# Two self attentions: the order of transposes and scores on TensorE

## The chip, the cores and the metric

The kernel runs on one core of a Trainium2 chip. A core has five engines with queues of their own: TensorE (PE in the profile; PEld is its weight load), VectorE (DVE), ScalarE (ACT), GpSimd (POOL) and SyncE (SP, which here issues DMAs). They meet only at semaphores. The metric is device time in microseconds of one execution; the time of a kernel is the median of several.

## What is computed

A decoder layer pair on x of 16 batch rows of 128 tokens with 256 features: six blocks, each `x = layernorm(x + block(x))`. The change touches the first and the fourth, which are self attentions with 16 heads of 16 features:

```python
x = _layernorm(x + _L0_attn_ref(x, wq, bq, wk, bk, wv, bv, wo, bo))   # causal, with biases
x = _layernorm(x + _L0_xattn_ref(ctx, ctx, x, ssm_kernel, D, 8))      # convolution
x = _layernorm(x + _L0_ffn_ref(x, ...))                               # mixture of experts
x = _layernorm(x + _L1_attn_ref(x, Wq, Wk, Wv, Wo))                   # no mask, no biases
...
scores = einsum('bhqd,bhkd->bhqk', q, k) * scale
attn   = softmax(scores)          # with the causal mask in the first
out    = einsum('bhqk,bhkd->bhqd', attn, v) @ wo.T + bo
```

## The kernel before

`attention_stage` is called twice, as a0 (line 2317: biases, causal mask, result handed on transposed to the convolution, and beside it the quantisation of the twelve blocks of expert weights of the next stage) and as a1 (line 2343: none of these). All 16 batch rows go through one software pipeline of periods, which `periods` (line 105) peels at both ends and runs as a loop of two periods in between. Every engine has a function `period` with its share of the work in a fixed order, written by hand. Row k's scores are made in period k; in the same period row k-1 has its probabilities transposed, multiplied with the values and put through the output projection, and row k+1 has its input transposed and projected.

Per row, with the lines of the profile:

- `x_transposed` (L371): TensorE turns the row of x (two transposes); it waits for the row's DMA (`xs_in`) and for `v_in`, as the bank also holds the values of the row before. ScalarE's `x_in` (L491) copies it to SBUF.
- `project` (L382) makes queries and keys in the PSUM bank `ps_qk`; ScalarE's `queries` (L498, L501) and VectorE's `keys` (L577, L580; they wait for `q_in`) read it. `project_values` (L388) and VectorE's `values_in` (L593, L595) follow.
- `scores` (L403): 16 small matmuls for 16 heads, after all exponentials of the row before (`p_ready`), since all scores lie in one set of four banks. In a0 four matmuls put the mask there first (L396).
- `row_max` (L601): VectorE takes the maxima in two halves. `exps` (L510): ScalarE takes the exponentials in four groups of four heads, groups 0 and 1 from the first half of the maxima; `queries` and `sums_in` (L524) of other rows stand between groups 1 and 2.
- `probs_transposed` (L412): four transposes for each group, groups 0 and 2 into the bank `ps_pT`, 1 and 3 into `ps_qk`, the projections' bank. Groups 2 and 3 wait until ScalarE has copied group 0 or 1 (`probs_in`, L519).
- `values` (L425), `sums_transposed` (L433), VectorE's `divide` (L613), `output` (L439 with the bias in a0, L441), VectorE's `result` (L618 and on), which ends with the row's layer norm, for which GpSimd takes the root (L695). In a0 `result_transposed` (L450) turns it for the convolution.

ScalarE's period is: `x_in(k+1)`, the copies of the four groups of k-1, exponentials 0 and 1 of k, `queries(k+1)`, `sums_in(k-1)`, exponentials 2 and 3. VectorE's is: `reciprocals(k-1)` (L607), `row_max(k)`, in a0 the scales of a block of weights, `keys(k+1)`, `divide(k-1)`, `values_in(k+1)`, in a0 the rounding of that block, `result(k-1)`. In a0 blocks of weights are handled in periods 2 to 13. SyncE loads row b of x as soon as row b-1 is transposed (L337), in a0 in turn with the blocks of weights (L342), and behind the last row what the next stage needs (L63).

TensorE's period before the change is the text of `period` in the diff below, with its minus lines.

Of the kernel before, what the change touches and what calls it, by code (L numbers as in the profile page):

```python
# [15 lines left out]
NB = 16  # L16
# [125 lines left out]
def count(value):  # L142

    return max(value, 0) if isinstance(value, int) else value
# [124 lines left out]
def attention_stage(nc, g, name, w, biases, causal, to_conv, ahead, mxw=None):  # L269
# [5 lines left out]
    with ExitStack() as ctx:  # L275
# [35 lines left out]
        qk_done, v_done, q_in, k_in, v_in = sem("qk_done"), sem("v_done"), sem("q_in"), sem("k_in"), sem("v_in")  # L311
# [19 lines left out]
        with nc.Block() as block:  # L331
# [31 lines left out]
            def _(pe):  # L363
# [3 lines left out]
                def x_transposed(b):  # L367
                    pe.wait_ge(xs_in, 16 * b + 16)
                    pe.wait_ge(v_in, b)
                    for c in range(KC):  # L370
                        m = nc.tensor.transpose(ps_xv[:, 0, c * P:(c + 1) * P], xs[:, c * P:(c + 1) * P], ident[:])  # L371
                    m.then_inc(xT_done, 1)

                def project(b):
                    pe.wait_ge(xT_in, b + 1)
                    pe.wait_ge(q_in, b)
                    pe.wait_ge(k_in, b)
                    pe.wait_ge(pT_in, count(PG * (b - 1)))
                    for i, k in enumerate(("wq", "wk")):
                        for mc in range(KC):  # L380
                            for kc in range(KC):
                                m = nc.tensor.matmul(ps_qk[:, i, mc, :], w[k][:, kc, mc * P:(mc + 1) * P],  # L382
                                                     xT[:, kc, :], start=kc == 0, stop=kc == KC - 1)
                    m.then_inc(qk_done, 1)

                def project_values(b):
                    for kc in range(KC):
                        m = nc.tensor.matmul(ps_xv[:, 1, :], xT[:, kc, :], w["wv"][:, kc, :],  # L388
                                             start=kc == 0, stop=kc == KC - 1)
                    m.then_inc(v_done, 1)  # L390

                def scores(b):
                    pe.wait_ge(p_ready, count(PG * b))
                    if causal:
                        for r in range(4):
                            nc.tensor.matmul(ps_s[:, r, :, :], g["ident_b"][:], mask[:], start=True, stop=False)  # L396
                    pe.wait_ge(q_in, b + 1)
                    pe.wait_ge(k_in, b + 1)

                    for c in range(KC):  # L400
                        for r in range(4):
                            rows = slice(32 * r, 32 * r + 32)
                            m = nc.tensor.matmul(ps_s[:, r, 2 * c:2 * c + 2, :], qT[rows, c, :],  # L403
                                                 kM[rows, c, :, :], start=not causal, stop=not causal or c == KC - 1)
                    m.then_inc(s_done, 1)

                def probs_transposed(b, i):
                    pe.wait_ge(p_ready, b * PG + i + 1)
                    if i >= 2:
                        pe.wait_ge(pT_in, count(b * PG + i - 1))  # L410
                    for e in range(4):
                        m = nc.tensor.transpose(pT_bank[i % 2][:, e, :], prob[:, 4 * GROUPS[i] + e, :], ident[:])  # L412
                    m.then_inc(pT_done, 1)

                def values(b, u, c):
                    if c == 0:
                        pe.wait_ge(v_in, b + 1)
                        if to_conv:
                            pe.wait_ge(nT_in, count(b - 1))
                        pe.wait_ge(y_read, b)  # L420
                    pe.wait_ge(pT_in, b * PG + 3 + c)
                    for e in range(2):
                        for t in range(4):
                            h = 8 * c + 2 * t + e
                            m = nc.tensor.matmul(ps_o[32 * t:32 * t + 32, 0, c, :], vz[u][:, h, :], probT[:, h, :],  # L425
                                                 start=e == 0, stop=e == 1)
                    if c == KC - 1:
                        m.then_inc(pv_done, 1)

                def sums_transposed(b):  # L430
                    pe.wait_ge(spread_ready, b + 1)
                    for c in range(KC):
                        m = nc.tensor.transpose(ps_o[:, 1, c, :], spread[:, 8 * c:8 * c + 8, :].rearrange("p h d -> p (h d)"), ident[:])  # L433
                    m.then_inc(rT_done, 1)

                def output(b):
                    pe.wait_ge(o_ready, b + 1)
                    if biases:
                        nc.tensor.matmul(ps_y[:, 0, :], ones_row[0:1, :], bo[0:1, :], start=True, stop=False)  # L439
                    for c in range(KC):  # L440
                        m = nc.tensor.matmul(ps_y[:, 0, :], oT[:, c, :], w["wo"][:, c, :],  # L441
                                             start=c == 0 and not biases, stop=c == KC - 1)
                    m.then_inc(y_done, 1)

                def result_transposed(b, u):
                    pe.wait_ge(xn_ready, b + 1)
                    pe.wait_ge(nT_in, b)
                    pe.wait_ge(y_read, min(b + 2, NB) if isinstance(b, int) else b + 2)
                    for c in range(KC):
                        m = nc.tensor.transpose(ps_o[:, 1, c, :], xn[u][:, c * P:(c + 1) * P], ident[:])  # L450
                    m.then_inc(nT_done, 1)

                def period(k, u, has):
                    if has(0):
                        scores(k)
                    if has(1):
                        x_transposed(k + 1)
                    if has(-1):
                        probs_transposed(k - 1, 0)
                        probs_transposed(k - 1, 1)  # L460
                    if has(-3) and to_conv:
                        result_transposed(k - 3, 1 - u)
                    if has(-1):
                        probs_transposed(k - 1, 2)
                        probs_transposed(k - 1, 3)
                        values(k - 1, 1 - u, 0)
                    if has(1):
                        project(k + 1)
                    if has(-1):
                        values(k - 1, 1 - u, 1)  # L470
                        sums_transposed(k - 1)
                    if has(1):
                        project_values(k + 1)
                    if has(-1):
                        output(k - 1)

                x_transposed(0)
                project(0)
                project_values(0)
                periods(pe, period, *span)  # L480

            @block.scalar
# [1935 lines left out]
```

## Time and profile before

| | us |
|---|---|
| median of 3 runs | 2020.06 (2018.81 to 2023.79) |
| the profiled execution | 2011.0 |
| its span, first to last instruction | 2009.2 |
| a0 in it | 16.3 to 270.6 |
| a1 in it | 686.5 to 880.2 |

The profile is one execution on the hardware. Times in a timeline are from its first instruction. A line of a timeline gives start, duration, engine, source line, instruction, the tile written and the tiles read, how many instructions were merged into the line, and in brackets how long the engine was idle before and what ended that. The list by line sums such lines over the span. The table of stretches gives each engine's busy time in a stretch, the granted TensorE clock as a share of the full one, and the DMA traffic.

### The profile page before, as it was taken

What the parts mean: (1) busy time and instruction counts of PE and PEld (TensorE: products, weight loads), DVE (VectorE), ACT (ScalarE), POOL (GpSimd) and SP (SyncE); (2) the same over time, 40 slices, a digit from 0 to 9 for tenths busy, and PEclk for the clock granted to TensorE, in tenths of its full rate; (3) what the DMA queues carried; (4) which work ended last, traced back from release to release, by engine and by line L of the source; (5) the groups of instructions that cost most, each with busy time, mean ns of one, the idle gap of its engine ahead of it and who ended that gap; (6) DMA issues with size and microseconds to landing.
All of it is one profiled execution on the core that took longest, in us unless ns stands there. A gap on an engine that the chain in (4) does not pass through costs nothing. (4 is left out here: it accounts for less than half of the span.)

```text
span 2009.2 us, 29801 instructions
## 1 busy us (share of the span) xinstructions
PE 1641.1 (82%) x8274; PEld 1084.2 (54%) x8294; DVE 1185.8 (59%) x2835; ACT 897.5 (45%) x2842; POOL 690.8 (34%) x685
## 2 busy tenths in 40 slices
PE   4877779754456488878999999999999779999995
PEld 3555544432233266645666666666666556676663
DVE  2888748679796545545666666666666342233246
ACT  3665520041341278745555555555555312333334
POOL 0333247214226400124344444344434037333321
PEclk9888889676777699988999999999999869999998
DMA  3111720010122100200000000000010152233352
GB/s 106 40 43 39 273 89 0 0 48 27 58 84 74 40 11 13 104 25 6 8 6 8 5 5 5 8 5 8 5 50 0 58 155 103 92 103 98 97 188 78
DMA packets 59949, 108.74 MB, mean 54 GB/s; under 512 B 8971, under 2 KB 44587, under 8 KB 59147
## 3 DMA queue, kind: packets, MB, share of 16 engines
q1 hardware_dynamic: 49443, 81.42, 12.1%
q0 software_dynamic: 9424, 25.08, 3.7%
q10 hardware_dynamic: 1008, 1.31, 0.2%
q8 instruction: 39, 0.64, 0.1%
q14 instruction: 35, 0.29, 0.0%
HBM read 60.10 MB, written 41.39 MB: 51 GB/s over the span
## 5 line engine op out<-in xcount | busy, mean ns | idle before, releaser
L1594 ACT ACTIVATE x_prob<-x_s,x_nb,x_rs 128x256 f32<-128x256 f32 x256 | 142.5, 562 | 183.5 <-DVE x_nb L1703 183.2
L510 ACT ACTIVATE a_prob<-a_ps_s,a_nmax 128x128 f32<-128x128 f32 x512 | 181.0, 400 | 17.1 <-DVE a_nmax L601 17.0
L1761 POOL TENSOR_TENSOR xT<-x_own,x_other 128x512 f32<-128x512 f32 x64 | 81.0, 1266 | 161.2 <-DVE x_other L1646 136.1
L1504 PE MATMUL x_s<-x_kT,x_qT 128*128 128x256 f32 x512 | 134.3, 386 | 0.0
L1522 PE MATMUL x_o<-x_pT,x_v 128*128 128x512 f32 x256 | 123.5, 605 | 6.3 <-ACT x_pT L1602 6.3
L1453 PE MATMUL x_F<-w_x_wq,x_xT 128*128 128x512 f32 x256 | 121.9, 599 | 7.2 <-ACT x_kT L1585 7.2
L2250 POOL DMA_INDIRECT moe_out<-m_ysb,m_place_u x79 | 75.7, 959 | 142.8 <-DVE m_ysb L2178 134.4
L510 ACT ACTIVATION_READ_ACCUMULATOR a_prob<-a_ps_s,a_nmax 128x1 f32 x512 | 122.8, 240 | 0.0
L1530 PE MATMUL x_p<-w_x_wo,xT 128*128 128x256 f32 x512 | 113.1, 379 | 0.0
L2002 PE MATMUL m_bank<-w_ex_gu,m_xTt 128*128 x316 | 108.6, 467 | 0.3 <-ACT m_xTt L2103 0.3
L2169 DVE TENSOR_TENSOR m_h<-m_bank,m_sl 128x176 f32<-128x176 f32 x79 | 27.0, 342 | 135.8 <-ACT m_sl L2113 135.8
L1530 PEld LDWEIGHTS x_p<-w_x_wo,xT 128*128 128x128 f32 x512 | 96.1, 190 | 12.9 <-issue 0.5
L1948 PE MATMUL m_bank<-mxq,xT 128*128 128x352 f32 x256 | 91.5, 486 | 9.7 <-DVE m_hs L2155 9.2
L1707 DVE RECIPROCAL x_rsum<-x_sums 128x2 f32<-128x2 f32 x128 | 21.3, 166 | 129.2 <-ACT x_prob L1594 129.2
L1504 PEld LDWEIGHTS x_s<-x_kT,x_qT 128*128 128x128 f32 x512 | 90.5, 194 | 7.9
L1701 DVE TENSOR_REDUCE x_mx<-x_s 128x2 f32<-128x512 f32 x128 | 87.6, 684 | 11.2 <-PE x_s L1504 7.4
L1711 DVE TENSOR_SCALAR x_prob<-x_prob,x_rsum 128x256 f32<-128x256 f32 x256 | 90.2, 394 | 4.5
L1515 PEld LDWEIGHTS x_p<-ident,x_prob 128*128 128x128 f32 x512 | 62.3, 142 | 47.8 <-issue 42.2
L2011 PE MATMUL m_bank<-w_ex_down,m_hT 88*128 x316 | 81.3, 379 | 0.5 <-ACT m_hT L2108 0.5
L1515 PE MATMUL x_p<-ident,x_prob 128*128 128x128 f32 x512 | 78.0, 275 | 4.2 <-DVE x_prob L1711 4.2
L695 POOL TENSOR_TENSOR a_rstd<-a_ve,mhalf 128x1 f32<-128x1 f32 x32 | 17.6, 549 | 181.1 <-DVE a_ve L157 181.1
L1602 ACT COPY x_pT<-x_p 128x512 f32<-128x512 f32 x128 | 75.8, 592 | 7.4 <-PE x_p L1515 7.0
(324 smaller groups left out, 4018.6 us busy)
## 6 DMA issues: line engine op xcount, KB each, us to landing
moe_in<-zero SPq DMA_DIRECT2D x20, 514.0 KB, 15.9
m_xs<-moe_in SPq DMA_DIRECT2D x79, 128.5 KB, 2.1
w_ex_gu<-moe_out SPq DMA_DIRECT2D x16, 512.0 KB, 7.4
a_wv<-in_L_ffn_mxw SPq DMA_DIRECT2D x12, 512.0 KB, 3.6
w_ex_gu<-in_L_ffn_expert_gu SPq DMA_DIRECT2D x1, 5632.0 KB
mx_out<-mx_ysb SPq DMA_DIRECT2D x10, 512.0 KB, 3.2
a_xs<-XA SPq DMA_DIRECT2D x32, 128.0 KB, 3.0
w_ex_down<-in_L_ffn_expert_down SPq DMA_DIRECT2D x1, 2816.0 KB
```

The costliest lines, as they stand in the source:

```text
L510: m = nc.scalar.activation(prob[:, h, :], ps_s[:, bank, at, :], ACT.Exp, bias=nmax[:, bank, at:at + 1], accum_out=sums[u][:, h:h + 1])
L1453: m = nc.tensor.matmul(F[bank].rearrange("p r d -> p (r d)"), x[:, kc, :], w[:, kc, :], start=kc == 0, stop=kc == KC - 1)
L1504: m = nc.tensor.matmul(ps_s[i % 2][:, e, :], qT[u][:, h // REP, h % REP, :], kT[u][:, h // REP].rearrange("p t s -> p (t s)"), start=True, ...
L1515: m = nc.tensor.transpose(ps_p[:, kt, e, :], prob[i % 2][:, e, kt * P:(kt + 1) * P], ident[:])
L1522: m = nc.tensor.matmul(ps_o.rearrange("p r d -> p (r d)"), v[u][:, kt, j * HD:(j + 1) * HD], pT[j % 2][:, kt].rearrange("p r s -> p (r s)" ...
L1530: m = nc.tensor.matmul(ps_y, oT[:, h, :], wo[:, h, :], start=h == 0, stop=h == H - 1)
L1594: m = nc.scalar.activation(prob[i % 2][:, e, :], ps_s[i % 2][:, e, :], ACT.Exp, bias=nb[:, h:h + 1], scale=rs[u][:, h:h + 1], accum_out=su ...
L1701: nc.vector.tensor_reduce(mx[:, hs], ps_s[i % 2][:], AX.X, ALU.max).then_inc(S["max_ready"], 1)
L1711: m = nc.vector.tensor_scalar(prob[i % 2][:, e, :], prob[i % 2][:, e, :], rsum[:, h:h + 1], None, ALU.mult)
L1948: m = nc.tensor.matmul(ps_h[e % 2], xT[:, r, kc, :], wsg[:, kc, e, :], start=kc == 0, stop=kc == KC - 1)
L2002: m = nc.tensor.matmul(ps_h[u], xTt[u][:, kc, :], weg[:, kc, bass.ds(e, 1), :].rearrange("p a f -> p (a f)"), start=kc == 0, stop=kc == KC ...
L2011: m = nc.tensor.matmul(ps_y[u], hT[u][:, i, :], wed[:, bass.ds(e, 1), i, :].rearrange("p a d -> p (a d)"), start=i == 0, stop=i == 1)
```

## The change

In TensorE's period the transposes of the next input and the first two groups of probabilities move ahead of the scores. As group 1 goes into the projections' bank, it now waits for queries and keys of the row whose scores follow; before, the scores had waited for the same.

```diff
@@ probs_transposed(b, i) @@
                     if i >= 2:
                         pe.wait_ge(pT_in, count(b * PG + i - 1))
+                    if i == 1:
+                        pe.wait_ge(q_in, min(b + 2, NB) if isinstance(b, int) else b + 2)
+                        pe.wait_ge(k_in, min(b + 2, NB) if isinstance(b, int) else b + 2)
                     for e in range(4):
@@ period(k, u, has) of TensorE @@
-                    if has(0):
-                        scores(k)
                     if has(1):
                         x_transposed(k + 1)
                     if has(-1):
                         probs_transposed(k - 1, 0)
                         probs_transposed(k - 1, 1)
+                    if has(0):
+                        scores(k)
                     if has(-3) and to_conv:
                         result_transposed(k - 3, 1 - u)
                     if has(-1):
                         probs_transposed(k - 1, 2)
                         probs_transposed(k - 1, 3)
                         values(k - 1, 1 - u, 0)
                     if has(1):
                         project(k + 1)
                     if has(-1):
                         values(k - 1, 1 - u, 1)
                         sums_transposed(k - 1)
                     if has(1):
                         project_values(k + 1)
                     if has(-1):
                         output(k - 1)
```

## Rows read from the trace of the kernel before

**Rows 1.** List by line, both attention stages; columns: line, engine, instruction, tiles, count | busy us, mean ns | idle before, releaser.

```profile
L491 ACT COPY a_xT<-a_ps_xv 128x256 f32<-128x256 f32 x32 | 11.9, 373 | 105.2 <-PE a_ps_xv L371 105.1
```

**Rows 2.** Table of stretches; columns in its first line.

```profile
core 0: us, PE busy (x) PEld busy (x) DVE busy (x) ACT busy (x) POOL busy (x), PEclk, DMA share, GB/s
160.00:210.00 50.00, 39.40 (x329) 27.31 (x330) 41.81 (x78) 31.10 (x142) 15.61 (x14) 0.90 0.15 48
...
720.00:780.00 60.00, 49.65 (x518) 37.62 (x517) 31.53 (x73) 48.70 (x222) 6.42 (x11) 1.00 0.04 14
```

**Rows 3.** Timeline of one a1 period; columns: start us, us, engine line instruction, [idle before <-releaser].

```profile
777.09 0.37 ACT L510 ACTIVATE a_prob<-a_ps_s,a_nmax 128x128 f32<-128x128 f32 x1
...
780.42 1.12 DVE L580 TENSOR_SCALAR a_kM<-a_ps_qk,half 128x128 f32<-128x128 f32 x4 [3.01 <-PE a_ps_qk L382]
...
781.93 1.13 PE L441 MATMUL a_ps_o<-w_a_wo,a_oT 128*128 128x256 f32 x4 [0.65 <-DVE a_oT L613]
...
783.87 1.15 PE L403 MATMUL a_ps_s<-a_kM,a_qT 32*128 32x256 f32 x16 [0.81 <-ACT a_prob L510]
...
784.95 0.44 PE L371 MATMUL a_ps_xv<-ident,a_xs 128*128 128x128 f32 x2
...
785.22 0.60 PE L412 MATMUL a_ps_pT<-ident,a_prob 128*128 128x128 f32 x4
...
785.49 0.37 ACT L491 COPY a_xT<-a_ps_xv 128x256 f32<-128x256 f32 x1 [1.87 <-PE a_ps_xv L371]
...
785.66 0.60 PE L412 MATMUL a_ps_qk<-ident,a_prob 128*128 128x128 f32 x4
...
786.38 2.30 DVE L601 TENSOR_REDUCE a_nmax<-a_ps_s 128x8 f32<-128x1024 f32 x2
...
786.59 0.63 PE L412 MATMUL a_ps_pT<-ident,a_prob 128*128 128x128 f32 x4 [0.33 <-ACT a_probT L519]
...
787.74 0.59 ACT L519 COPY a_probT<-a_ps_qk 128x512 f32<-128x512 f32 x1
...
788.22 0.37 ACT L510 ACTIVATE a_prob<-a_ps_s,a_nmax 128x128 f32<-128x128 f32 x1
```

**Rows 4.** Timeline of a0, a quantised period.

```profile
114.61 2.30 DVE L601 TENSOR_REDUCE a_nmax<-a_ps_s 128x8 f32<-128x1024 f32 x2
...
115.81 0.37 ACT L510 ACTIVATE a_prob<-a_ps_s,a_nmax 128x128 f32<-128x128 f32 x1 [2.74 <-DVE a_nmax L601]
```

**Rows 5.** Timeline of a1, the period before that of rows 3.

```profile
766.15 0.37 ACT L510 ACTIVATE a_prob<-a_ps_s,a_nmax 128x128 f32<-128x128 f32 x1
...
775.13 2.29 DVE L601 TENSOR_REDUCE a_nmax<-a_ps_s 128x8 f32<-128x1024 f32 x2
```

**Rows 6.** Timeline of a1, first exponentials of row 1 and row 15.

```profile
710.98 0.37 ACT L510 ACTIVATE a_prob<-a_ps_s,a_nmax 128x128 f32<-128x128 f32 x1
...
865.38 0.37 ACT L510 ACTIVATE a_prob<-a_ps_s,a_nmax 128x128 f32<-128x128 f32 x1
```

**Rows 7.** Timeline of a1, its second period, at a low clock.

```profile
703.54 0.41 DVE L595 COPY a_vz<-a_ps_xv 128x256 f32<-128x256 f32 x1
...
705.25 1.49 PE L403 MATMUL a_ps_s<-a_kM,a_qT 32*128 32x256 f32 x16 [4.42 <-ACT a_prob L510]
...
706.68 0.69 PE L371 MATMUL a_ps_xv<-ident,a_xs 128*128 128x128 f32 x2
...
707.16 1.06 PE L412 MATMUL a_ps_pT<-ident,a_prob 128*128 128x128 f32 x4
...
708.01 1.06 PE L412 MATMUL a_ps_qk<-ident,a_prob 128*128 128x128 f32 x4
```

**Rows 8.** Timeline of a0, its first period.

```profile
26.40 1.17 PE L396 MATMUL a_ps_s<-a_mask,ident_b 128*128 128x512 bf16 x4
...
27.06 0.41 DVE L593 TENSOR_TENSOR a_vz<-a_ps_xv,w_a_bv 128x256 f32<-128x256 f32 x1
27.50 1.15 PE L403 MATMUL a_ps_s<-a_kM,a_qT 32*128 32x256 f32 x16
```


## The prediction

> **What bounds the kernel now.** I read the list by line first, for the lines of the two attention stages. ScalarE's copy of the transposed input stands out: 105 us of idle time over 32 copies, nearly all of it released by TensorE's transposes of the input [rows 1]. So ScalarE stands still until TensorE, done with other things, comes to these transposes. The table of stretches then says where an engine is full: in a0, while the expert weights are quantised, VectorE is busy 41.8 of 50 us; in a1 none is, ScalarE leading with 48.7 of 60 us, and the granted TensorE clock is 1.00 [rows 2]. A stage in which no engine is full is bounded by a loop of waits, and the timeline of one a1 period shows it [rows 3]. Call E the start of a batch row's first exponential. The last exponential of the row before releases the scores at 783.87 (0.81 us of idle, ended by ScalarE); the input's transposes follow at 784.95, two groups of probabilities at 785.22 and 785.66; ScalarE copies the input at 785.49 after 1.87 us of idle, then four groups, and behind the last copy (787.74) the next exponentials start at 788.22, with no idle: their maximum, reduced from 786.38, was there before. The loop is exponentials, scores, transposes, copies, exponentials. VectorE runs beside it and has room.
>
> In a0's quantised periods it is otherwise: the maximum starts at 114.61, and the exponentials wait for it until 115.81, 2.74 us of idle [rows 4]. There VectorE sets E, and TensorE's order is off the path.
>
> **The change part by part, a1 first.** Nothing is added but two waits; ten transposes of a period (2 of the input, 8 of probabilities) go from behind the scores to ahead of them.
>
> *ScalarE's path in the new order.* Count from E = 777.09 [rows 3]. The output matmuls start at E+4.84 and take 1.13, so TensorE is free at E+5.97; now it waits there until the scores at E+6.78. In the new order it fills that with transposes: 0.27 us from the input to group 0, 0.44 from group 0 to group 1, and 0.44 again for group 1, in all 1.15, to E+7.1. What the border from the last transpose to the first score costs is not in the trace. From below it is nothing (the input's transposes follow the scores without a gap: 783.87+1.15 against 784.95); from above 0.33, the gap between the end of group 1 (785.66+0.60) and group 2 at 786.59, which has a wait in it. I take 0.1, nearer to the row without a wait. The scores start at E+7.2, 0.4 later than now. ScalarE copies the input and groups 0 and 1 straight behind its exponentials, without the 1.87 us of idle. Group 2 comes 1.08 behind the start of the scores (as 784.95 stands behind 783.87), at E+8.3, and takes 0.63; two copies at steps of 0.48 (787.74 to 788.22) bring the exponentials to E+9.9, or E+10.13 with the dear border.
>
> *VectorE's path, which is late next.* From E, eight exponentials and the queries lead to the keys at E+3.33 (780.42; the row names the projections as their releaser, but by the code the keys wait for the queries too, which ScalarE makes behind those eight exponentials), then division, output matmuls, residual, statistics and reciprocals to the maximum at 786.38, E+9.29 [rows 3]. Only the last step needs the scores, and they end at about E+8.4. In the other parity it is E+8.98 (766.15 to 775.13), without the branch of the loop [rows 5]. The exponentials start 1.20 behind the maximum where they wait for it (114.61 to 115.81) [rows 4]. VectorE thus allows E+10.18 and E+10.49, 10.34 on average, later than ScalarE's 9.9: it becomes the bound. Now the 14 periods from row 1 to row 15 take (865.38−710.98)/14 = 11.03 each [rows 6]. Gain: 14 × (11.03−10.34) = 9.7 us. With one dear border ScalarE's 10.13 is still below 10.18; with two (behind the scores too) it is 10.46, the average 10.48, and the gain 7.7.
>
> *From row 0 to row 1 of a1* the clock is low [rows 7]: scores at 705.25 after 4.42 us of idle, and between them and group 2 stand the input and groups 0 and 1, from 706.68 to 708.01+1.06, 2.39 us. That leaves the path; it can go into the idle time once the values of row 1 are read (703.54+0.41), 1.3 us ahead of the scores. So 1.3 to 2.39 is won; I take 1.8.
>
> *a0.* Its twelve quantised periods gain nothing. What hides the scores, late by 1.15, is the VectorE work ahead of the maximum, which waits for nothing at 114.61; without that cover up to 1.15 would show in each [rows 4]. The first row loses: the input's transposes of row 1 now wait for values_in(0), until 27.06+0.41, and the mask's matmuls (1.17), which ran beside the keys from 26.40, come behind them. The scores start at 27.47+0.44+1.17 = 29.1 (the input's two transposes take 0.44 [rows 3]) instead of 27.50: +1.6 us [rows 8]. The step from row 0 to row 1 is that of a1, but with masks to place as well: between 0 and −2.39, I take −1.2. Two more periods without quantisation gain 0 to 0.7 each, and since the masks too go behind the transposes I take 0.3. Sum for a0: −0.2, between +1.6 and −2.2.
>
> *Waits and queues.* Group 1 now waits for queries and keys itself, since its bank is that of the projections. The keys end at 780.42+1.12 = 781.54, before the output matmuls begin [rows 3]: nothing is paid. Behind it on TensorE are queued group 1 and the scores, and ScalarE's second copy and VectorE's maximum wait for these. The input's transposes wait for values_in, which VectorE does right behind the division that releases the output matmuls, so it is over while they run. With these transposes SyncE's next load of a row is issued earlier; it is wanted a whole period later, so that is worth nothing. The next stage's weights follow the last row on the same queue; they are issued behind the transposes of row 14, so they move forward with the stage that they are to be there for.
>
> *A rule against it.* The clock stays at 1.00 in a1 although the input and four groups stand there in one run of eighteen transposes [rows 2, 3]. The Trainium skill ("TensorE: Matmul & The Clock Gate", Part 4: PE-mode transpose) says that a transpose does not count as TensorE being busy in the way a matmul does, and that the full clock does not engage for it. By that, ten transposes ahead of the scores would run at the lower level, which is rival 2; the trace of a1 does not bear it out.
>
> **Sum.** −9.7 −1.8 −0.2 = −11.7 us; bounds −7.4 (−7.7, −1.3, +1.6) and −14.3 (−9.7, −2.39, −2.2). The profiled execution took 2011.0 (span 2009.2) and would take 1999.3. The median of the runs, 2020.06, lies 9 us above it; that difference is carried over, so 2020.06−11.7 = 2008.4. Some 0.3%, 6 us, is what a measurement of this kernel can tell from no change.
>
> **The rivals.** (1) *ScalarE stays the bound.* If 0.33 us is lost at both borders and 0.15 more in the sequencer's added waits, ScalarE's path is E+10.6: 14 × 0.43 + 1.3 = 7.3 us, 2013. Against it: the sequencer has 2.3 us from the release of the output matmuls to the new start of the scores. (2) *Slower: the clock falls in a1.* If TensorE has the lower of its two levels (1.2 instead of 2.4 GHz) in this run, things last as at a1's start [rows 7]: input and two groups 2.39, scores to the next transposes 1.43 (705.25 to 706.68), a group 0.85 behind the one before (707.16 to 708.01) and 1.06 long. Scores start at E+8.5, group 2 at E+9.9, group 3 ends at E+11.8, exponentials at E+12.3, 1.26 later than now: 14 × 1.26 = 17.6 us, 2038. It decides once the path gets 1.1 us longer than my 9.9. For it: the run now stands right behind a wait, that for the division. Against it: the clock of 1.00, and that TensorE waits less than before. (3) *No change*: the time comes back, because VectorE's chain hangs on the scores at a place that I don't see, or the next stage starts on something else. Then 2019. Against it: the steps of that chain as counted, and that what the next stage waits for is issued from the queue that moves too.
>
> **How the numbers follow.** Forecast 0.72 (by its bounds 2005.8 to 2012.7), rival 1 0.10, rival 2 0.09, rival 3 0.09. The likeliest is 2008.4. Below I add the runs' own scatter to the bound; above, rival 1 and half of rival 3 are taken in: 2003 to 2018. Faster by over 0.3% (below 2014.0): 0.72 and 0.06 of rival 1, 0.78. Within 0.3%: 0.04 of rival 1 and 0.08 of rival 3, 0.12. Slower: rival 2 and the rest, 0.10.
>
> **What would show it.** In a1: the input's transposes about 1.0 behind the start of the output matmuls, then two groups, then scores; no idle ahead of the input's copy; an idle time ahead of the first exponential, released by the maximum; E to E alternating between 10.2 and 10.5. In a0: unchanged distances in the quantised rows and a first maximum 1.6 later. It is wrong if the exponentials still follow the fourth copy without idle (rival 1), if the granted clock of 720 to 780 is below 1.00 (rival 2), or if E to E falls and the next stage starts no earlier (rival 3).

## The result, and the profile after

The changed kernel takes 1999.97 us (median of 4 runs, 1987.27 to 2002.03) against 2019.94 before (also 4 runs). The ratio of the runs is 0.9888, 95% interval 0.9859 to 0.9917; the two medians alone give 0.990. It is faster, by 20 us instead of the 11.7 forecast, and lies below the range of 2003 to 2018. A second set of 6 runs (after_again below) has 0.988 (0.9853 to 0.9907). Its profiled execution took 1999.32 us (span 1997.5).

List by line and table of stretches of the changed kernel, against [rows 1, 2] (lines behind 411 are 3 higher now):

```profile
L494 ACT COPY a_xT<-a_ps_xv 128x256 f32<-128x256 f32 x32 | 12.1, 379 | 40.2 <-PE a_ps_xv L371 40.2
```

```profile
core 0: us, PE busy (x) PEld busy (x) DVE busy (x) ACT busy (x) POOL busy (x), PEclk, DMA share, GB/s
160.00:210.00 50.00, 41.37 (x380) 30.25 (x380) 41.27 (x78) 30.81 (x135) 15.67 (x14) 0.93 0.16 52
700.00:720.00 20.00, 15.29 (x165) 12.02 (x167) 9.96 (x23) 17.88 (x87) 1.77 (x3) 1.00 0.04 14
720.00:780.00 60.00, 50.87 (x540) 39.89 (x537) 34.03 (x84) 50.67 (x231) 6.96 (x12) 1.00 0.04 13
```

ScalarE's idle time ahead of the input's copy fell from 105 to 40 us, and the clock of a1 stays at 1.00. One period of a1, against [rows 3]:

```profile
769.48 0.37 ACT L513 ACTIVATE a_prob<-a_ps_s,a_nmax 128x128 f32<-128x128 f32 x1 [0.34 <-DVE a_nmax L604]
...
774.32 1.13 PE L444 MATMUL a_ps_o<-w_a_wo,a_oT 128*128 128x256 f32 x4 [1.09 <-DVE a_oT L616]
...
775.29 0.38 PE L371 MATMUL a_ps_xv<-ident,a_xs 128*128 128x128 f32 x2
775.51 0.60 PE L415 MATMUL a_ps_pT<-ident,a_prob 128*128 128x128 f32 x4
...
775.78 0.37 ACT L494 COPY a_xT<-a_ps_xv 128x256 f32<-128x256 f32 x1
...
775.94 0.60 PE L415 MATMUL a_ps_qk<-ident,a_prob 128*128 128x128 f32 x4
...
776.47 1.15 PE L403 MATMUL a_ps_s<-a_kM,a_qT 32*128 32x256 f32 x16
...
777.55 0.66 PE L415 MATMUL a_ps_pT<-ident,a_prob 128*128 128x128 f32 x4
...
778.24 0.58 ACT L522 COPY a_probT<-a_ps_pT 128x512 f32<-128x512 f32 x1 [1.03 <-PE a_ps_pT L415]
...
778.73 0.59 ACT L522 COPY a_probT<-a_ps_qk 128x512 f32<-128x512 f32 x1
778.77 2.29 DVE L604 TENSOR_REDUCE a_nmax<-a_ps_s 128x8 f32<-128x1024 f32 x2
...
779.97 0.37 ACT L513 ACTIVATE a_prob<-a_ps_s,a_nmax 128x128 f32<-128x128 f32 x1 [0.65 <-DVE a_nmax L604]
```

The output matmuls are followed by the input's transposes, two groups, and the scores at 776.47, E+6.99. The input's copy has no idle time ahead of it. The first exponential now waits for the maximum (0.65 us, released by VectorE): E to E is 10.49 here and 10.17 in the other parity (the loop makes two periods in turn). First exponentials of rows 1 and 15, against [rows 6]: 143.75 us for the 14 periods instead of 154.40.

```profile
707.81 0.38 ACT L513 ACTIVATE a_prob<-a_ps_s,a_nmax 128x128 f32<-128x128 f32 x1
...
851.56 0.37 ACT L513 ACTIVATE a_prob<-a_ps_s,a_nmax 128x128 f32<-128x128 f32 x1 [0.27 <-DVE a_nmax L604]
```

In a0's quantised rows, against [rows 4], the first exponential still waits for VectorE, as 117.34 shows:

```profile
117.34 0.37 ACT L513 ACTIVATE a_prob<-a_ps_s,a_nmax 128x128 f32<-128x128 f32 x1 [1.77 <-DVE a_nmax L604]
```

### The profile page after: what moved, and what is told of

It reads as the page before. It is cut to its first block and busy times, and to the rows that moved or that the text cites. A ratio compares the mean times of both kernels' runs of the same rounds, so it can differ in the third digit from the quotient of the medians.

```text
span 1997.5 us, 29842 instructions
## 1 busy us (share of the span) xinstructions
PE 1633.3 (82%) x8294; PEld 1087.4 (54%) x8294; DVE 1185.4 (59%) x2835; ACT 897.4 (45%) x2842; POOL 690.6 (35%) x685
## 5 line engine op out<-in xcount | busy, mean ns | idle before, releaser
L513 ACT ACTIVATION_READ_ACCUMULATOR a_prob<-a_ps_s,a_nmax 128x1 f32 x512 | 128.9, 252 | 0.0
L604 DVE TENSOR_REDUCE a_nmax<-a_ps_s 128x8 f32<-128x1024 f32 x64 | 73.7, 1193 | 11.4 <-PE a_ps_s L403 11.4
```

The costliest lines, as they stand in the source:

```text
L513: m = nc.scalar.activation(prob[:, h, :], ps_s[:, bank, at, :], ACT.Exp, bias=nmax[:, bank, at:at + 1], accum_out=sums[u][:, h:h + 1])
```

## The experiments

The theory: in a1 the loop through scores, transposes and copies was the bound, with the change VectorE's chain is; a0's quantised rows have always hung on VectorE. Rivals: TensorE or ScalarE still binds; each moved group pays by itself; and, for the part of the gain that the sum lacks, that the change also shortens the stages behind a1.

**The two kernels again.** Both unchanged, the kernel before and the changed one, on one chip.

> The kernel before once more, unchanged, to see how far two executions of it lie apart and in which stage. Theory A: a0 254.2 and a1 193.6 again within 0.5 us, and the expert stage at the end (409.5 us in the first profile) some 5 to 10 us longer this time, as the first profiled execution was 9 us faster than the median. Theory B: the untouched stages take what they took in the first profile (718.3 and 409.5) within 1 us. Ratio 1.000 within 0.003.

> The changed kernel once more. In the first profiles the two attention stages together are 14.7 us shorter (a1 193.6 to 180.0, a0 254.2 to 253.2), while the medians differ by 20. Theory A: only the attention stages are shorter, and the rest is scatter of the untouched stages: the ratio of many runs tends to 1 - 14.7/2020 = 0.9927, a1 again takes 180 us, and the stages behind it scatter by several us. Theory B: the change makes the stages behind a1 shorter too: the ratio stays at 0.989 to 0.990, with the untouched stages some 5 us shorter than in the kernel before.

Ratios to the kernel before beside them: 0.9995 (0.9973 to 1.0016) and 0.988 (0.9853 to 0.9907). Stages of the four traces, from the first to the last instruction on their tiles, in us:

| | a0 | a1 | cross attention | experts, to the end |
|---|---|---|---|---|
| before | 254.2 | 193.6 | 718.3 | 409.5 |
| before_again | 256.8 | 194.5 | 717.7 | 415.9 |
| changed | 253.2 | 180.0 | 715.2 | 414.8 |
| after_again | 253.0 | 180.1 | 718.1 | 403.1 |

a1 repeats within 0.9 us. a0 repeats within 0.2 in the new order, but is 2.6 longer in before_again, where 0.5 had been expected. The expert stage, which is the same code in all, differs by 12 us between two executions of one kernel: a long form and a short one. The waits in 170 us of its middle, first for the changed kernel, then for after_again (who waited for whom: us in total, times, longest):

```profile
PEld m_bank L1989 <- DMA m_xs<-moe_in: 18.2, 38, 1.8
PE m_bank L1989 <- DMA m_xs<-moe_in: 8.7, 8, 1.4
```

```profile
PEld m_bank L1989 <- DMA m_xs<-moe_in: 10.3, 45, 0.5
```

In the long form here TensorE waits up to 1.8 us for a gathered tile's DMA, in the short one 0.5 at most, and PE itself not at all. Of all 17 traces of this study (those below included) 9 have the long form (414.2 to 416.6), 7 the short one (402.8 to 406.8), and the first profile of the kernel before lies between (409.5). Over whole traces PE waits 10.5 to 12.6 us in all for these tiles in the nine long ones, 0 to 1.6 in the seven short ones and 6.0 in the one between, so the two forms go with these waits. The ratio of 0.988 is below theory A's 0.9927, but against theory B the stages behind a1 are no shorter in after_again than in the kernel before, except that the expert stage has its short form.

**Each attention alone.** The order depends on the stage:

```diff
+                ahead_of = not causal     # a1_only; causal in a0_only
                 def period(k, u, has):
+                    if has(0) and not ahead_of:
+                        scores(k)
                     ...
-                    if has(0):
+                    if has(0) and ahead_of:
                         scores(k)
```

> The new order in the second attention alone, a0 as before. If the prediction's account of a1 holds, nearly all of the gain is here: a1 180 us instead of 193.6, a0 254.2 as before, 13.6 us less by the profile's stages. If a0 gave more than its 1.0 us in the runs, this falls short of the changed kernel by that.

> The new order in the first attention alone. By the account VectorE sets the twelve quantised periods and nothing moves there: a0 253.2 instead of 254.2, first exponentials about 1.3 us later, the last two steps 2.4 us shorter, a1 193.6: faster by 1 us, which is no measurable difference. If TensorE's order mattered in the quantised periods (0.7 us each as in a1), a0 would be 8 us shorter.

a1_only: a1 179.9, a0 256.3, ratio 0.991 (0.9882 to 0.9939). a0_only: a0 252.5, a1 194.5, ratio 0.9933 (0.9911 to 0.9956). The changed stages come out as expected, and a0's quantised rows keep 14.95 and 15.35 in a0_only; a0 in a1_only, which is not changed there, takes 2.1 more than in the first profile. But the ratio of a0_only is 13 us below 1, where its stages show 2 to 4 and no measurable difference had been expected. The runs thus hold something besides the attention stages.

**A longer chain on VectorE.** One memset of 128x512 per period of a1, ahead of the reciprocals, in each kernel:

```diff
+                    if has(0) and extra is not None:
+                        nc.vector.memset(extra[:], 0.0)
                     if has(-1):
                         reciprocals(k - 1, 1 - u)
```

> The kernel before with one more VectorE instruction per period of a1: a memset of 128x512 (0.48 us, 0.55 from start to start) ahead of the reciprocals, in VectorE's chain to the maximum. If in the kernel before the loop through scores, transposes and copies is the bound, and VectorE has 0.64 to 0.76 us of room (maximum + 1.20 against the first exponential), row to row stays at 10.94 and 11.13 and a1 at 193.6 to 194.5. If VectorE had been the bound all along, each period is 0.55 longer, a1 8 us longer.

> The changed kernel with the same memset in every period of a1. If VectorE's chain is the bound now, all of it is paid: 10.17 and 10.48 become about 10.7 and 11.0, a1 180.0 becomes 188. If TensorE's or ScalarE's path is the bound instead, row to row stays within 0.1.

In the kernel before nothing moves: 10.94 and 11.13, a1 194.2. In the changed kernel it is 10.49 and 10.84, a1 187.8. Timelines of the two:

```profile
799.61 0.48 DVE L650 MEMSET a_extra<- 128x512 f32 x1 [0.17 <-DVE XA L628]
...
800.12 2.29 DVE L602 TENSOR_REDUCE a_nmax<-a_ps_s 128x8 f32<-128x1024 f32 x2
...
801.77 0.37 ACT L511 ACTIVATE a_prob<-a_ps_s,a_nmax 128x128 f32<-128x128 f32 x1
```

```profile
794.66 0.48 DVE L653 MEMSET a_extra<- 128x512 f32 x1 [0.17 <-DVE XA L631]
...
795.17 2.29 DVE L605 TENSOR_REDUCE a_nmax<-a_ps_s 128x8 f32<-128x1024 f32 x2
...
796.37 0.37 ACT L514 ACTIVATE a_prob<-a_ps_s,a_nmax 128x128 f32<-128x128 f32 x1 [0.66 <-DVE a_nmax L605]
```

The same memset stands ahead of the same maximum; without the change the exponentials start 1.65 behind it with no idle, with the change 1.20 behind it after 0.66 us of waiting for it. That VectorE's chain is the bound after the change, and was not before, is shown. Of the 0.5 expected 0.34 is paid in a period: VectorE's idle time stays, the memset sets the reciprocals back by 0.40, and the maximum follows them 0.11 later instead of 0.17. That a1 still comes out at the 188 expected is luck: 5.0 us of the 7.8 are paid in the 14 periods, 2.7 in the step from row 0 to row 1, where the clock comes in (below).

**The change in parts.**

```diff
                     if has(1):
                         x_transposed(k + 1)
+                    if has(0):                     # input_ahead
+                        scores(k)
                     if has(-1):
                         probs_transposed(k - 1, 0)
+                    if has(0):                     # input_and_g0
+                        scores(k)
+                    if has(-1):
                         probs_transposed(k - 1, 1)
-                    if has(0):
-                        scores(k)
```

> The change in part: only the input's transposes go ahead of the scores, both groups of probabilities stay behind them. Group 0 then comes 0.27 us earlier behind the scores than in the kernel before, and its copy, which waited for it, too. By the account row to row falls by 0.27, from 11.03 to 10.76 on average, 4 us over a1, and the maximum is still not waited for. If the idle time of ScalarE ahead of the input's copy (1.87 us) were itself the gain, this part would bring nearly all of it: 10.33.

> The change in part: input and group 0 ahead of the scores, group 1 behind them. By the account group 1's transposes come at E+7.75, the copies at 7.0, 8.4, 8.9 and 9.8, exponentials could start at E+10.3: 10.28 where VectorE allows 10.17, 10.48 where VectorE sets it, 10.38 on average against 10.33 with group 1 ahead too. So group 1 ahead should be worth 0.7 us in a1. If each moved group pays for itself, it is 10.33 + 0.44, a1 6 us longer than with the whole change.

input_ahead: 10.73 in both parities, as counted (10.76); a1 189.8. ScalarE's idle time ahead of the input's copy falls as far as with the whole change (40.7 us over both stages), but the wait moves to the copies of groups 0 and 2 (76.5 us ahead of them instead of 19.2). That idle time was thus no gain by itself. input_and_g0: 10.20 and 10.49 against 10.17 and 10.48 for the whole change. Its timeline shows that the fourth copy (785.13) almost binds:

```profile
784.70 2.29 DVE L605 TENSOR_REDUCE a_nmax<-a_ps_s 128x8 f32<-128x1024 f32 x2
...
785.13 0.58 ACT L523 COPY a_probT<-a_ps_qk 128x512 f32<-128x512 f32 x1 [0.32 <-PE a_ps_qk L415]
...
785.90 0.37 ACT L514 ACTIVATE a_prob<-a_ps_s,a_nmax 128x128 f32<-128x128 f32 x1 [0.18 <-DVE a_nmax L605]
```

Group 1 ahead is worth 0.01 to 0.03 us in a period. a1 of input_and_g0 is still 2.7 us longer (182.7), where 0.7 had been expected: 2.2 of that lie in the step from row 0 to row 1, 11.10 instead of 8.86, where the clock comes in (below).

**The end of the layer norm behind the next maximum.** This shortens VectorE's chain, in each kernel; the second form also keeps the scores of row 0 first.

```diff
                     layer_norm_stats(...).then_inc(ve_ready, 1)
+                    cb.end()
+                def normalised(b, u):
                     dve.wait_ge(rstd_ready, b + 1)
                     ...
@@ period of VectorE @@
                     if has(0):
                         row_max(k)
+                    if has(-2):
+                        normalised(k - 2, u)
@@ period of TensorE, tail_later_row0 @@
+                    alone = isinstance(k, int) and k == 0
+                    if alone:
+                        scores(k)
                     ...
-                    if has(0):
+                    if has(0) and not alone:
                         scores(k)
```

> The kernel before with a shorter chain on VectorE: the end of a row's layer norm (from the wait for the root on: normalising into two tiles) goes behind the next maximum. In a1 the loop through scores, transposes and copies binds, so nothing moves: 10.94 and 11.13, a1 194. In a0's quantised rows VectorE's chain is the bound, and some 1.2 us per row come off (15.15 to 13.9), a0 some 14 us shorter. If VectorE's chain were the bound in a1 too, row to row would fall there as well.

> The changed kernel with the same shorter chain on VectorE. By the account VectorE's chain is the bound in a1 now, and behind it stands ScalarE's path at E+9.73 (copy of group 3 at E+9.25 in the changed kernel, plus 0.48): row to row 10.33 becomes 9.75 to 9.9, a1 180 becomes 173; a0 14 us shorter as in the sibling kernel. Sum about 21 us below the changed kernel, ratio 0.979 to the kernel before or less. If the bound in a1 after the change were TensorE's or ScalarE's path, a1 would stay at 180.

> As the last one, and in row 0 of both attentions the scores go first, as in the kernel before. That takes back the loss of the first row of a0, where the scores wait behind values_in and the mask's matmuls for the input's transposes: first exponential 13.4 us behind the stage's first instruction instead of 14.9. a1's first row keeps its time within 0.3. Some 1.4 us below the last kernel, which only the stages of the profile can show.

before_tail_later: 10.95 and 11.14 in a1, unmoved (a1 195.9, as the end of the last row's layer norm now comes later); a0's rows fall to 13.43 and 13.74, a0 to 232.7, more than expected. after_tail_later: 9.74 in a1 in every period but the last (9.64), the value of ScalarE's path in the changed kernel (E+9.25 for the last copy and 0.48); a1 176.7, a0 231.1; ratio 0.9757 (0.9707 to 0.9806). a1 had been expected at 173; the step from row 0 to row 1 takes 11.52 instead of 8.86, and the stage ends 1.5 us later behind the first exponential of its last row. Its timeline in a1:

```profile
755.34 2.36 DVE L604 TENSOR_REDUCE a_nmax<-a_ps_s 128x8 f32<-128x1024 f32 x2
...
756.38 0.59 ACT L522 COPY a_probT<-a_ps_qk 128x512 f32<-128x512 f32 x1
...
756.85 0.38 ACT L513 ACTIVATE a_prob<-a_ps_s,a_nmax 128x128 f32<-128x128 f32 x1
```

The exponentials again follow the last copy without idle: the bound has gone back to ScalarE's path. tail_later_row0 takes 1960.04 us (median of 4) against 2017.96, ratio 0.9741 (0.969 to 0.9792), the fastest here: a0 228.1, a1 175.8. The first exponential of a0 comes 14.0 us behind the stage's start instead of 15.0, where 13.4 had been expected. The two stages are 3.9 us shorter than in after_tail_later, where 1.4 had been expected; among them are 1.1 in a1's step from row 0 to row 1 and 1.6 in a0's last step, two steps whose length goes with the granted clock (below).

**Where the rest comes from.** The two added waits alone in the old order; each written twice, in the old and in the new order; and two waits that are always met on GpSimd:

```diff
+                    if i == 1:                      # waits_only; twice in the others
+                        pe.wait_ge(q_in, ...)
+                        pe.wait_ge(k_in, ...)
@@ waits_pool, GpSimd @@
                     pool.wait_ge(rec_ready, b + 1)
                     pool.wait_ge(rT_done, b)
+                    pool.wait_ge(q_in, b + 1)
+                    pool.wait_ge(k_in, b + 1)
```

> The kernel before with the two added waits of the change, in the old order, where they are always met already. Row to row in a1 stays 10.94 and 11.13, a1 194, a0 254 to 257. It tells apart where the rest of the gain comes from. So far the last stage takes either about 403 or about 415 us in a trace, in kernels that don't differ there. Theory A (chance): it takes either with the frequency of the kernel before, ratio 1.000 within 0.003. Theory C (the added instructions move the program's code, and the last stage hits its short form more often): with the order unchanged, half of the runs lie near 2005, ratio about 0.997.

> The kernel before in the old order with each of the two added waits written twice, so that TensorE's program moves by twice as many instructions as with the two waits alone. a1 194, a0 254 to 257 again. If the place of TensorE's code decides which form the last stage takes (theory C), this shift can hit another form than the two waits did: nearly all runs long (ratio 1.000) or nearly all short (0.995). By chance (theory A) it takes the forms as often as the kernel before beside it, and as the two waits did: some of each.

> The kernel before with two waits that are always met in GpSimd's program instead of TensorE's, ahead of the spread reciprocals. a1 194, a0 254 to 257. If it is TensorE's code that matters, this one behaves as the kernel before: long form in 8 runs of 10, ratio 0.999 to 1.001. If any added instruction does it, it is like the two waits on TensorE: 0.997. By chance 1.000 within 0.003.

> The changed kernel with its two waits written twice. They are met by then, so the attention stages stay (a0 253, a1 180 within 0.5). Ratio by the attention stages alone 0.9915. If the last stage's form goes with TensorE's code, it is the same in nearly all runs here, and the ratio is 0.9915 (long, as before) or 0.986 (short); by chance between.

| | ratio | a0 | a1 | experts, in the trace |
|---|---|---|---|---|
| waits_only | 0.9968 (0.9938 to 0.9998) | 256.5 | 194.3 | 402.8 |
| waits_four | 0.999 (0.997 to 1.001) | 250.7 | 193.5 | 406.8 |
| waits_pool | 1.0012 (0.9991 to 1.0033) | 257.3 | 193.7 | 415.0 |
| after_waits_four | 0.990 (0.987 to 0.9931) | 252.9 | 180.3 | 414.2 |

The waits cost nothing in the attentions. waits_only is 6 us faster by its ratio, without any change of the order, though the interval all but reaches 1: 9 of its 12 runs lie at or below 2009.38, where of the kernel before beside it 6 of 17 do. With twice as many waits 2 of 11 runs lie there and with the waits on GpSimd none of 12; the kernel before beside these two has 3 of 23. after_waits_four has 2 of 6 near 1989 and the others at 2000 to 2002.4. So neither theory came out clean. 9 of 12 against 6 of 17 can still be chance; that the short form goes with the build, with the place of TensorE's code or with the order of the work is not shown, and stays open.

## Why the prediction was wrong

**Right: the mechanism and its sizes in a1's periods.** Scores at E+6.99 (7.2 predicted; the border from the last transpose cost nothing), group 2 at E+8.07 (8.3), last copy allowing E+9.73 (9.9), VectorE's 10.17 and 10.48 (10.18 and 10.49). The next bound was named, and the two kernels with the memset show it. The waits cost nothing, the quantised rows nothing, and rivals 1 and 2 did not come: the exponentials wait for the maximum, and the granted clock of 720 to 780 stayed at 1.00. What failed is the size of three terms of the sum, and the bounds around them.

**Mis-sized: the 14 periods, −9.7, measured −10.65.** I took the mean of both parities for all, and the bound of −14.3 left this term no room beyond −9.7. The peeled periods at the ends are shorter: 10.19 from row 1 to 2 and 9.89 from 14 to 15, where 11.02 and 11.07 stood.

**Mis-sized: a1's step from row 0 to 1, −1.8, bounds −1.3 and −2.39, measured −2.94** (11.80 to 8.86). The failing step is that the clock would be low there with the new order too, as in [rows 7]. Timeline of the changed kernel there:

```profile
703.87 0.41 PE L371 MATMUL a_ps_xv<-ident,a_xs 128*128 128x128 f32 x2 [3.40 <-DVE a_vz L598]
...
704.12 0.60 PE L415 MATMUL a_ps_pT<-ident,a_prob 128*128 128x128 f32 x4
...
704.55 0.60 PE L415 MATMUL a_ps_qk<-ident,a_prob 128*128 128x128 f32 x4
...
705.08 1.15 PE L403 MATMUL a_ps_s<-a_kM,a_qT 32*128 32x256 f32 x16
...
706.16 0.66 PE L415 MATMUL a_ps_pT<-ident,a_prob 128*128 128x128 f32 x4
```

TensorE waited 3.40 us, then ran the transposes, instead of waiting 4.42 us up to the scores. The granted clock of 700 to 720 is 1.00 instead of 0.91 (the kernel before's row is below), the transposes take 0.60 a group instead of 1.06, the scores 1.15 instead of 1.49.

```profile
700.00:720.00 20.00, 13.97 (x122) 10.12 (x121) 7.66 (x21) 14.95 (x72) 1.16 (x2) 0.91 0.02 7
```

All four traces whose a1 is that of the changed kernel agree (8.86 to 8.87). But it is no sure gain, and that the moved transposes kept the clock up is not shown: in after_tail_later TensorE runs the same transposes behind a wait of the same length, and they and the scores take the low level's times:

```profile
682.07 0.66 PE L371 MATMUL a_ps_xv<-ident,a_xs 128*128 128x128 f32 x2 [3.41 <-DVE a_vz L598]
682.52 1.06 PE L415 MATMUL a_ps_pT<-ident,a_prob 128*128 128x128 f32 x4
...
684.37 2.09 PE L403 MATMUL a_ps_s<-a_kM,a_qT 32*128 32x256 f32 x16
```

The granted clock of 681 to 682 is 0.50 there, so it had fallen while TensorE was still waiting. The step takes 11.52 in that trace, 11.58 in after_slow_dve and 10.42 in tail_later_row0; in the eight traces with a1 in the old order it takes 11.72 to 12.11, on average 11.95. So it gains about 3 us where the clock stays at 1.00, but only some 0.4 in the two traces where the low clock that the prediction had assumed comes within the wait, less than the least (1.3) that it counted; why it fell in one trace and not in another stays open. The rule of the Trainium skill that I weighed ("TensorE: Matmul & The Clock Gate", Part 4) is not borne out by the changed kernel: transposes alone stood between the wait and the scores, and the clock did not fall. The profile lists them as MATMUL, and does not tell whether they run in the transpose mode of which the page speaks.

**Mis-sized: a0, −0.2, measured −1.0 in the first pair of traces.** The bounds were +1.6 and −2.2. The first row lost 1.3 (1.6 predicted). Timeline:

```profile
28.04 0.41 DVE L596 TENSOR_TENSOR a_vz<-a_ps_xv,w_a_bv 128x256 f32<-128x256 f32 x1
28.60 0.41 PE L371 MATMUL a_ps_xv<-ident,a_xs 128*128 128x128 f32 x2 [1.44 <-DVE a_vz L596]
28.85 1.03 PE L396 MATMUL a_ps_s<-a_mask,ident_b 128*128 128x512 bf16 x4
...
29.80 1.15 PE L403 MATMUL a_ps_s<-a_kM,a_qT 32*128 32x256 f32 x16
```

The transposes wait for values_in (1.44 us of idle) and the masks follow, as said. The step from row 0 to 1 gave 0.2 in this pair (1.2 predicted; 0.9 by the means of the traces), from 1 to 2 0.59 (0.3), and the last, from 14 to 15, 1.86 (15.16 to 13.30) where I had 0.3. In the changed kernel the transposes and in part the masks run at the low level in that step, the scores at the full one:

```profile
245.76 1.06 PE L415 MATMUL a_ps_pT<-ident,a_prob 128*128 128x128 f32 x4
...
246.61 1.06 PE L415 MATMUL a_ps_qk<-ident,a_prob 128*128 128x128 f32 x4
...
247.46 1.52 PE L396 MATMUL a_ps_s<-a_mask,ident_b 128*128 128x512 bf16 x4
...
248.91 1.15 PE L403 MATMUL a_ps_s<-a_kM,a_qT 32*128 32x256 f32 x16
```

But its length goes with the granted clock, and not with the order alone. The table of stretches (columns as above) from the first exponential of row 14 to that of row 15, for the kernel before, the changed one and waits_four, which has the old order:

```profile
236.65:251.80 15.15, 12.26 (x85) 7.94 (x89) 7.65 (x16) 8.79 (x40) 1.16 (x2) 0.77 1.03 401
238.56:251.86 13.30, 9.46 (x75) 6.53 (x74) 7.03 (x16) 8.97 (x40) 1.16 (x2) 0.87 1.03 374
236.72:248.71 11.99, 9.32 (x86) 6.52 (x89) 7.14 (x16) 8.79 (x40) 1.16 (x2) 1.00 1.03 392
```

The old order takes 11.99 at a clock of 1.00, and the new one 14.89 at 0.77 (after_slow_dve), 0.3 less than the old one at that clock. By these traces the order is worth the 0.3 predicted, and the rest of the 1.86 goes with the clock.

Means over the traces: in a0 seven with the old order have 255.4 and five with the new one 252.7; in a1 it is 194.0 (seven) and 180.1 (four). The change is worth 13.9 in a1 and 2.7 in a0, together 16.6 us, where the sum had 11.7 and at most 14.3. a1 repeats within 1.0 us in either order; a0 in the old order ranges from 250.7 to 257.3, so by this scatter its 2.7 is uncertain by some 2 us.

**Not the cause: the 9 us carried over.** The 2008.4 is the median of the runs less the sum, so the profiled execution has no part in it. With 16.6 in place of 11.7 it would have been 2003.5; 1999.97 was measured, and the cause of the last 3.4 us stays open. The mix of the expert stage's two forms is not what moved the two medians of the result: judged by their times, both are of the long form. Two profiled executions in that form, before_again (2020.91) and the changed kernel (1999.32), lie 21.6 apart: 14.5 in a1, 3.6 in a0, 1.1 in the expert stage and 2.5 in the cross attention, which takes 715.2 to 720.9 in the 17 traces without being changed. Over more runs the mix may add to the gain: 7 of the 16 runs of the changed kernel (after_waits_four included) lie below 1992, where 13 of all 78 runs of the kernel before lie below 2010. That the change does this is not shown.

The 9 us were no constant of the kernel either: before_again's profiled execution took 9.9 more than the first one, and of that 6.4 is the expert stage (409.5 and 415.9) and 2.6 a0. That the profiled 1999.3 was forecast to the tenth is luck: between the first two traces the attentions give 14.6 us instead of 11.7, the cross attention 3.1, and the expert stage, 5.3 longer, takes about as much back. And the range was too narrow below: it went 2.8 us past the bound of the sum, where one stage alone has two forms 12 us apart.

Rival 3 had it that the time comes back behind a1. It does not: in the changed kernel a1 ends 13.9 us earlier (866.3 instead of 880.2), and the stage behind it starts 13.9 earlier.

## What to carry to other kernels

Where an engine with work to spare waits between two steps of a loop, put the next step's transposes into that wait, and count which chain is late next: here it was VectorE's, only 0.6 to 0.8 us behind, and it decided the gain in a1. A dummy instruction on the chain held to be next, in both kernels, shows in two runs whether it binds. Taking work out of that chain then brought the kernel to 2.6% below the one before in all (tail_later_row0), more than twice the change itself; most of that further gain came in a0 (252.7 to 228.1), where VectorE had been the bound from the start. Where a step contains a wait at which the clock can fall, give its term the times of both levels. Before comparing one profiled execution with another or with the median, look for the stage in which two executions of one kernel differ.

## What the runs showed of the hardware

The expert stage has two forms, about 403 and 415 us, with the same instructions; in the long one PE waits 10.5 to 12.6 us in all for DMAs of gathered tiles, in the short one 0 to 1.6. Two waits that are always met went with a ratio of 0.9968 (0.9938 to 0.9998) in one build, and more of them with 0.999 (0.997 to 1.001) in another. Behind a wait of TensorE of 3.4 us at the start of a1 the granted clock stayed at 1.00 in four traces and had fallen to 0.50 within the wait in after_tail_later; the step takes 8.86 and 11.52 us. In a0's last step the old order took 15.15 us at a granted clock of 0.77 and 11.99 at 1.00.
